# GpSimd makes half of the low parts of stage 2's split weights, and the last weight tile is split too

## The edit

The low half of columns 1024 to 2047 is made by a GpSimd tensor_tensor with a semaphore of its own, w_lo_upper; VectorE keeps columns 0 to 1023. The waits for a tile's low halves, on TensorE, on the load queue and on GpSimd, now name both. Tile 15 is split as the others are, so ScalarE, VectorE and GpSimd each get its half tiles as new work and TensorE does three fp32r products for each of its banks. GpSimd's subtractions stand in its program between the loads that it issues: the loads of B22 of quad 0 and of B11 and B21 of quad 1 come after that of tile 15. xt_hi and xt_lo grow by one tile.

```diff
--- before.py
+++ after.py
@@ -32,7 +32,7 @@
 CTX_TILES = B * KT
 ATT_TILES = 2 * KT
 LATE = 1
-SPLIT = range(2, KT - 1)
+SPLIT = range(2, KT)
 CHUNKS = FT // 4
 DOWN_TILES = NB * CHUNKS
 HALF = FT // 2
@@ -179,6 +179,7 @@
         weight_ready = sem("weight_ready")
         w_hi_ready = sem("w_hi_ready")
         w_lo_ready = sem("w_lo_ready")
+        w_lo_upper = sem("w_lo_upper")
         x_hi_ready = sem("x_hi_ready")
         weight_used = sem("weight_used")
         x2_copied = sem("x2_copied")
@@ -296,7 +297,11 @@
 
             def load_weights_again(k, s, first):
 
-                sp.wait_ge(*((weight_used, k - 3) if first else (w_lo_ready, k * 2 - 2 * (3 + SPLIT.start))))
+                if first:
+                    sp.wait_ge(weight_used, k - 3)
+                else:
+                    sp.wait_ge(w_lo_ready, k - (3 + SPLIT.start))
+                    sp.wait_ge(w_lo_upper, k - (3 + SPLIT.start))
                 load_weights(k, s)
 
             for load, k, s in ((load_mask, 0, 0), (load_weights, 0, 1), (load_mask, 1, 2), (load_weights, 1, 3),
@@ -317,7 +322,8 @@
                 load_mask_again(k + 1, 2 * ((k + 1) % 4))
                 load_weights_again(k, 2 * (k % 4) + 1, False)
 
-            sp.wait_ge(w_lo_ready, 2 * (KT - 4 - SPLIT.start))
+            sp.wait_ge(w_lo_ready, KT - 4 - SPLIT.start)
+            sp.wait_ge(w_lo_upper, KT - 4 - SPLIT.start)
             sp.dma_start(raw[:, RAW - 1, 0:D // 2], w_t[KT - 1][:, 0:D // 2]).then_inc(raw_in[RAW - 1], 16)
             sp.dma_start(raw[:, RAW - 1, D // 2:], w_t[KT - 1][:, D // 2:]).then_inc(last_half_in, 16)
 
@@ -361,13 +367,29 @@
                                    src[f0 + 2 * n:f0 + 2 * n + 2, :, k0:k0 + D // 2].rearrange("a p c -> p a c")
                                    ).then_inc(w_in[n % 2][x], 16)
 
+            def upper_low(k):
+
+                half = slice(D // 2, D)
+                pool.wait_ge(w_hi_ready, 2 * (k - SPLIT.start + 1))
+                nc.gpsimd.tensor_tensor(w_lo[:, k % 2, half], raw[:, 2 * (k % 4) + 1, half],
+                                        w_hi[:, k % 2, half].bitcast(F32), ALU.subtract).then_inc(w_lo_upper, 1)
+
+            for k in range(SPLIT.start, 11):
+                upper_low(k)
             pool.wait_ge(mask_read, 13)
             load_quad(0, B11)
+            upper_low(11)
             pool.wait_ge(mask_read, 14)
             load_quad(0, B12)
-            pool.wait_ge(w_lo_ready, 2 * (12 - SPLIT.start + 1))
+            upper_low(12)
+            pool.wait_ge(w_lo_ready, 12 - SPLIT.start + 1)
+            pool.wait_ge(w_lo_upper, 12 - SPLIT.start + 1)
             load_quad(0, B21)
-            pool.wait_ge(w_lo_ready, 2 * (13 - SPLIT.start + 1))
+            upper_low(13)
+            upper_low(14)
+            upper_low(15)
+            pool.wait_ge(w_lo_ready, 13 - SPLIT.start + 1)
+            pool.wait_ge(w_lo_upper, 13 - SPLIT.start + 1)
             load_quad(0, B22)
             load_quad(1, B11)
             load_quad(1, B21)
@@ -491,7 +513,7 @@
                 if k in SPLIT:
                     for xs, ws in ((xt_hi, w_hi), (xt_lo, w_hi), (xt_hi, w_lo)):
                         last = nc.tensor.matmul(out, xs[:, k - SPLIT.start, rows], ws[:, k % 2, cols],
-                                                start=False, stop=False)
+                                                start=False, stop=k == KT - 1 and ws is w_lo)
                     return last
                 return nc.tensor.matmul(out, xt32[:, k, rows], raw[:, (2 * k + 1) % RAW, cols],
                                         start=k == 0, stop=k == KT - 1)
@@ -499,7 +521,7 @@
             def weights_are_there(k, h):
 
                 if k in SPLIT:
-                    pe.wait_ge(w_lo_ready, 2 * (k - SPLIT.start) + h + 1)
+                    pe.wait_ge(w_lo_ready if h == 0 else w_lo_upper, k - SPLIT.start + 1)
                 else:
                     pe.wait_ge(weight_ready, NB + 2 * k - 1 + h)
 
@@ -784,6 +806,7 @@
             for k in range(KT - 4, KT - 1):
                 mask_sum(k + 1, (k + 1) // 4, (k + 1) % 4)
                 weights_high(k, k % 4, False)
+            weights_high(KT - 1, 3, False)
 
             for j in range(NB):
                 if j == NB - 1:
@@ -1109,13 +1132,12 @@
                     dve.wait_ge(last_half_in, 16)
                 mask_weights(2 * m + 1, NBLK // 2, NBLK)
 
-            def split_tile(k, round, m):
-                masked_tile(k, round, m)
-                for h in range(2):
-                    half = slice(h * D // 2, (h + 1) * D // 2)
-                    dve.wait_ge(w_hi_ready, k * 2 - (2 * SPLIT.start - 1 - h))
-                    vec.tensor_tensor(w_lo[:, m % 2, half], raw[:, 2 * m + 1, half],
-                                      w_hi[:, m % 2, half].bitcast(F32), ALU.subtract).then_inc(w_lo_ready, 1)
+            def split_tile(k, round, m, in_halves=False):
+                masked_tile(k, round, m, in_halves)
+                half = slice(0, D // 2)
+                dve.wait_ge(w_hi_ready, k * 2 - (2 * SPLIT.start - 1))
+                vec.tensor_tensor(w_lo[:, m % 2, half], raw[:, 2 * m + 1, half],
+                                  w_hi[:, m % 2, half].bitcast(F32), ALU.subtract).then_inc(w_lo_ready, 1)
 
             def x_low(n, lo, hi):
 
@@ -1139,7 +1161,7 @@
                     split_tile(i * 4 + m, i, m)
             for k in range(KT - 4, KT - 1):
                 split_tile(k, k // 4, k % 4)
-            masked_tile(KT - 1, KT // 4 - 1, 3, in_halves=True)
+            split_tile(KT - 1, KT // 4 - 1, 3, in_halves=True)
 
 
             def t1(n):
```

## The program it belongs to

```python
x = x + fake_quant(layernorm(x)) @ fake_quant(ctx)            # stage 1
block_mask = mask.reshape(64, 32, 64, 32).sum(axis=(1, 3)) > 0
w_masked = weight * repeat(block_mask, 32, 32)                # 2048 x 2048, fp32
x = x + einsum('bsk,nk->bsn', layernorm(x), w_masked)         # stage 2
x = x + (silu(n @ gate.T) * (n @ up.T)) @ down.T              # stage 3, n = layernorm(x)
```

## The kernel as it stood

| what | value |
|---|---|
| time, median of 3 runs | 723.19 us (723.18 to 724.01) |
| the profiled execution: time, span | 724.53 us, 722.7 us |
| granted TensorE clock | 0.999 |
| TensorE busy | 682.3 us (94%) |
| VectorE busy | 553.3 us (77%) |
| ScalarE busy | 291.6 us (40%) |
| GpSimd busy | 112.3 us (16%) |
| L493, the split products, share of the chain that ended last | 8% |

### Its profile

One profiled execution on the slowest core, in us unless ns is written; L12 is line 12 of the kernel. 1 busy time (PEld: TensorE's weight loads), 2 busy tenths in 40 slices (PEclk: granted clock), 3 DMA queues, 4 the chain that ended last, 5 costly groups with the idle time before them and its releaser, 6 DMA issues.

```text
span 722.7 us, 11434 instructions
## 1 busy us (share of the span) xinstructions
PE 682.3 (94%) x4642; PEld 489.1 (68%) x4642; DVE 553.3 (77%) x647; ACT 291.6 (40%) x401; POOL 112.3 (16%) x177
## 2 busy tenths in 40 slices
PE   0797889999999999999999999999999999999997
PEld 0342436888688888888888888888885444444443
DVE  3878788999899977777677767776789898594337
ACT  2898959788444332323332323233355132100000
POOL 0000000003103313221321232122010111111100
PEclk9999999999999999999999999999999999999999
DMA  9999996999939999999899999998872999999971
GB/s 365 419 419 422 421 421 275 423 420 335 211 59 173 210 211 197 168 176 198 152 168 172 197 159 163 175 193 145 155 149 50 172 168 185 212 176 234 172 146 58
DMA packets 49962, 161.21 MB, mean 223 GB/s; under 512 B 4216, under 2 KB 4472, under 8 KB 41464
## 3 DMA queue, kind: packets, MB, share of 16 engines
q0 software_dynamic: 38528, 88.09, 67.3%
q1 hardware_dynamic: 11376, 72.41, 24.4%
q10 hardware_dynamic: 8, 0.00, 0.0%
HBM read 246.47 MB, written 2.10 MB: 344 GB/s over the span
## 4 chain that ended last, share of the span: by engine, by line
PE 67%; DVE 14%; ACT 9%; issue 5%; DMA 4%; ACTq 0%; DVEq 0%; POOL 0%; POOLq 0%
PE bank L549 39%; PE bank L630 19%; PE bank L493 8%; ACT q L711 5%; DMA ring_odd<-in_up 2%; DVE stats L931 2%; DVE conv L1006 1%; DMA ring<-in_down 1%; DVE hid_a L1259 1%; DVE X L1026 1%; ACT raw L744 1%; DVE raw L1095 1%; DMA spread<-in_x_zp 1%; DVE xs L1179 1%; ACT xt L735 1%
## 5 line engine op out<-in xcount | busy, mean ns | idle before, releaser
L549 PE MATMUL bank<-xc,ring 128*128 128x256 f16 x2016 | 222.7, 273 | 0.3 <-DVE quad L1216 0.3
L549 PEld LDWEIGHTS bank<-xc,ring 128*128 128x128 f16 x2016 | 197.2, 98 | 23.9 <-issue 1.1
L549 PE MATMUL bank<-xc,ring_odd 128*128 128x256 f16 x1024 | 113.9, 273 | 0.8 <-ACT quad L867 0.8
L549 PEld LDWEIGHTS bank<-xc,ring_odd 128*128 128x128 f16 x1024 | 100.1, 98 | 12.7 <-issue 1.1
L442 PE MATMUL bank<-conv,xt 128*128 128x512 f16 x256 | 60.6, 389 | 11.9 <-DVE conv L1006 9.8
L711 ACT ACTIVATE q<-raw,small 128x2048 uint8<-128x2048 f32 x32 | 64.2, 2086 | 0.0
L442 PEld LDWEIGHTS bank<-conv,xt 128*128 128x128 f16 (+1 forms) x256 | 24.9, 100 | 46.7 <-issue 16.4
L399 POOL DMA_DIRECT2D ring<-in_down x56 | 29.6, 531 | 164.4 <-PE bank L630 143.0
L360 POOL DMA_DIRECT2D ring<-in_gate x28 | 20.3, 725 | 221.2 <-ACT raw L744 110.0
L1006 DVE TENSOR_SCALAR conv<-q,small 128x2048 f16<-128x2048 uint8 x32 | 40.9, 1283 | 13.8 <-ACT q L711 13.8
L630 PE MATMUL bank<-ring,hid_c 128*128 128x512 f16 x224 | 49.7, 379 | 0.0
(11 more groups left out here) (140 smaller groups left out, 938.6 us busy)
## 6 DMA issues: line engine op xcount, KB each, us to landing
raw<-in_ctx SPq DMA_DIRECT2D x32, 1024.0 KB, 11.5
ring<-in_down POOLq DMA_DIRECT2D x56, 512.0 KB, 7.8
raw<-in_mask_t SPq DMA_DIRECT2D x16, 1024.0 KB, 11.9
raw<-in_w_t SPq DMA_DIRECT2D x15, 1024.0 KB, 10.3
ring<-in_gate POOLq DMA_DIRECT2D x28, 512.0 KB, 11.0
ring<-in_up POOLq DMA_DIRECT2D x28, 512.0 KB, 13.9
ring_odd<-in_gate POOLq DMA_DIRECT2D x26, 512.0 KB, 10.8
ring_odd<-in_up POOLq DMA_DIRECT2D x26, 512.0 KB, 13.1
```

What stands on the lines that cost most here:

```text
L549: last = nc.tensor.matmul(to[:, g * 2 * P:(g + 1) * 2 * P], w_block(n, x, p)[:, g, k, :], xc[:, c, k, :, :].rearrange("p h r -> p (h r)"), ...
```

## Forecast, written ahead of the run

TensorE set the pace at 5.44 us a tile; VectorE and GpSimd taking turns would need 5.9. Over 13 tiles 6 us, plus 2 for xt_lo, less 1.4 at the last tile, about 7 us: 730 us, range 722 to 736.

## Timing with the edit

Slower: a run takes 1.9% more time than it did.

The changed kernel took 737.31 us (median of four runs, 736.57 to 737.92), beside 723.6 us for the kernel before on the same chip: ratio 1.0189, 95% interval 1.0177 to 1.0202. It is slower by 13.7 us, twice what was forecast. The profiled execution took 737.92 us, with a span of 736.1 us.

What follows compares the result with a forecast made beforehand.

Steps and rivals of the forecast that it cites:

- the turn-taking: In split tiles, VectorE's three remaining products and GpSimd's subtraction, each reading two SBUF operands, run one after another: 5.9 us a tile.
- GpSimd takes 2.4 us: GpSimd's new subtraction for a half tile was judged at twice VectorE's 1.18 us, so 2.4 us.
- a tile needs 5.9 us where TensorE needs 5.44: Per split tile, 3 x 1.18 + 2.4 = 5.9 us if the engines take turns, 0.5 us over TensorE's 5.44.
- 6 us and 2 us for xt_lo: Slower pace over 13 tiles costs 6 us; the 2.0 us product that makes xt_lo no longer hides, adding 2.
- the last tile's split saves 1.4 us: At the last tile, TensorE's eight products take 0.68 us each when split, not 0.86 in fp32: 1.4 us less.
- the later loads cost nothing: Three quad loads behind GpSimd's last subtractions go out some 15 us later, well before TensorE needs them: priced at nothing.
- The strongest way to the other side: Engines don't block each other, GpSimd's 2.4 us fits inside TensorE's 5.44, last tile's 1.4 kept: 721.8 us; faster 0.12, same 0.2.

## Afterwards

### Why the prediction had the right cause and half of the loss

The prediction was 730 us, in a range of 722 to 736; the kernel took 737.31 us against 723.6 before. It forecast slower, which was right, and gave 7 of the 13.7 us. The sum was 6 us for a slower pace over 13 tiles, 2 us for the product that makes xt_lo, less 1.4 us gained at the last tile. Measured, the first two together are 9.05 us, and the last tile costs 4.5 us in place of giving 1.4 back.

**The main cause.** VectorE's products and GpSimd's subtraction, which both read two SBUF operands, take turns, so moving a subtraction from one to the other did not relieve VectorE: it put a slower engine's 2.41 us in place of VectorE's 1.18 us into the same line. With GpSimd writing the same columns for 2.97 us a tile but reading nothing, the mask products went back from 4.16 to 2.36 us a pair and the kernel took 726.83 us, 10.5 us less than the change. The Trainium skill ("SBUF — State Buffer", Who interferes with whom) says that a VectorE instruction with two SBUF inputs contends with a GpSimd one that reads SBUF and not with one that only writes; both halves of that are what these runs show. The prediction had called the turn-taking a judgement. A GpSimd instruction that reads a single SBUF operand was not tried.

**The step "GpSimd takes 2.4 us": right.** It took 2.41 us. The Trainium skill ("GPSIMD Engine Reference", Performance versus the Vector engine) has 4497 ns for 2048 columns; an estimate of half of it, 2.25 us, is 7% under the measured time.

**The step "a tile needs 5.9 us where TensorE needs 5.44": right, in part by luck.** VectorE's low halves of tiles 2 and 15 start at 117.45 and 197.23 us, and the one step with the xt_lo product takes 8.90 us, so the other twelve take (79.78 - 8.90) / 12 = 5.91 us. Nine of them took 5.8 or 5.9. The sum (three VectorE products and one subtraction) had left out VectorE's small operations, 0.42 us, without a reason; they ran beside the subtraction and cost nothing. In the three others a small tensor_scalar was caught behind GpSimd, for 2.4 in place of 0.2 us, and they took 6.2, which brings the mean to 5.9.

**The step "6 us and 2 us for xt_lo": 1 us short.** With tile 15 left in fp32 and GpSimd on the other tiles, the kernel took 732.86 us, 9.05 us over the kernel before, where the sum had 8 without the last tile's part. In the changed kernel twelve steps are 0.47 us over TensorE's 5.44, 5.6 us together, and the one with the xt_lo product is 3.5 us over, 9.1 in all. The 1 us is in that step: it is 3.0 us longer than the others. VectorE stood idle for 1.71 us in it until ScalarE had made xt_hi, and the product itself took 2.81 us in place of 2.02; it had grown by one tile and begun 0.66 us before a GpSimd subtraction ended.

**The step that failed: "the last tile's split saves 1.4 us".** It cost 4.5 us (737.31 - 732.86), so this term was wrong by 5.9 us, nearly all of the miss. It counted TensorE's shorter products and took them as a saving after it had itself found that TensorE would be waiting for data; a waiting engine returns nothing for a faster product. What it left out is the work that the split puts behind the last mask product, ahead of the statistics:

- the rounding and a low half in series. With VectorE making every low half and only the last tile's split added, the kernel took 726.05 us, 2.2 us over the kernel before, since the rounding had to wait for TensorE to give back a buffer, and t1 and the statistics for the low halves;
- a collision with t1, a VectorE subtraction for stage 3 with two SBUF operands. In the changed kernel GpSimd's last subtraction took 4.45 us, because t1 had started on VectorE 0.03 us earlier. With t1 moved behind it, the subtraction took 2.38 us. The median fell by 2.1 us to 735.22 us, but part of that is the clock (next point): between one execution of each kernel with the lower clock, 737.92 and 737.14 us, moving t1 was worth 0.8 us;
- TensorE's clock. In the changed kernel TensorE waited for 1.77 us up to 198.51 us, and about 1 us later its matmuls were 0.42 us apart in place of 0.227. The granted clock read 0.50 between 200 and 205 us, that is, the lower of its two levels, 1.2 in place of 2.4 GHz. Its six matmuls ahead of the last statistics took 2.94 us, where 6 x 0.227 = 1.36 us is their time at the full clock. With t1 moved, the one execution whose mean granted clock was 0.993 took 737.14 us, and the three at 1.000 took 734.59 to 735.64 us, so the lower clock went with 1.5 to 2.6 us there. Why it fell in one of these four and in all four of the changed kernel is open; that the shorter wait helped is not shown.

At the full clock and without the collision, then, the last tile still cost 1.7 to 2.8 us over the 732.86 us of the kernel with that tile in fp32. That is near the 2.2 us of the first point; the rest of the 4.5 us is the collision and the clock, and how it divides between them is not measured in the changed kernel itself.

**The step "the later loads cost nothing": right.** They went out some 23 us later than before, not 15, and the delay of row tile 0's last statistics, 13.4 us, is still the whole difference in span (736.1 - 722.7 us).

**The strongest way to the other side,** that the engines don't block each other and the time is 721.8 us, did not come about. Even with the blocking of the products gone, the kernel with GpSimd writing only took 726.83 us, as its chain still ran through the last tile's rounding and low half.

### What to carry to other kernels

Before work is moved from VectorE to GpSimd, ask whether the instructions on both sides read two SBUF operands; if so, add both engines' times and compare that sum, not each engine's load, with the pace of the stage. A saving on an engine counts only while that engine sets the pace: where the same change makes it wait, the saving is nothing. A tile at the end of a stage has no next tile to hide its preparation, so each step of preparation added there is paid in full.

### What the runs showed of the hardware

- Which engine waits is a matter of who starts first, by hundredths of a microsecond. A VectorE tensor_scalar on 128 x 64 elements that started at 157.34 us, 0.04 us after a GpSimd subtraction, lasted 2.42 us; one that started at 163.57 us, 0.04 us before the next subtraction, lasted 0.19 us. The Trainium skill ("SBUF — State Buffer", Who interferes with whom) says that issue order decides who blocks, and that a tensor_scalar can take the shared pair as well; the rows agree.
- Fills by GpSimd (three in a row, in place of each subtraction), which read nothing, left VectorE's two-operand products at 2.36 us a pair but held up the same small tensor_scalar, 0.83 in place of 0.19 us, until the first fill was over. So the kinds of VectorE instruction that a GpSimd instruction holds up depend on whether it reads or only writes.
- A fill of 128 x 1024 fp32 elements took GpSimd 0.95 us, the subtraction on as many elements 2.41 us.
